# 16-head attention: maxima in pairs of 512 keys, rests that share a buffer, turned maxima in the score ring

**Profile.** How to read it: one execution, slowest core, us unless ns; L and a number is a source line. 1 busy time by engine, 2 the same in 40 slices (tenths; PEclk the granted TensorE clock), 3 DMA queues, 4 the chain that set the end, 5 groups by cost and what they waited for, 6 DMA issues and landing times. The chain is left out here.

```text
span 3644.0 us, 63094 instructions
## 1 busy us (share of the span) xinstructions
PE 3391.9 (93%) x21900; PEld 2020.3 (55%) x21900; DVE 2494.9 (68%) x5808; ACT 1520.4 (42%) x2718; POOL 226.7 (6%) x251
## 2 busy tenths in 40 slices
PE   8979999999999999769977999977999999999999
PEld 5643222222222222258854545546989898989888
DVE  4538888888888888250013444438888888888885
ACT  4534777777777777412211222212222222222221
POOL 0021100000000000030000000000000000000000
PEclk9987999999999999879988999998999999999999
DMA  5687646465554642141120212112000000000000
GB/s 213 240 253 94 82 64 84 67 78 73 74 78 67 85 63 33 52 174 38 37 86 30 90 59 71 60 55 103 9 13 10 12 10 12 10 12 10 12 10 9
DMA packets 144167, 239.79 MB, mean 66 GB/s; under 512 B 22808, under 2 KB 100224, under 8 KB 143488
## 3 DMA queue, kind: packets, MB, share of 16 engines
q1 hardware_dynamic: 134768, 220.67, 28.6%
q0 software_dynamic: 4608, 12.59, 1.1%
q10 hardware_dynamic: 4624, 4.46, 0.4%
HBM read 170.38 MB, written 66.86 MB: 65 GB/s over the span
## 5 line engine op out<-in xcount | busy, mean ns | idle before, releaser
L656 DVE TENSOR_REDUCE at_pmax<-at_psm 128x2 f32<-128x800 f32 (+1 forms) x1024 | 968.1, 986 | 115.8 <-PE at_psm L504 94.0
L597 ACT ACTIVATE ring<-at_pss 128x512 f32<-128x512 f32 (+1 forms) x1664 | 865.2, 600 | 302.6 <-PE at_pss L518 298.3
L518 PE MATMUL at_pss<-at_qs,at_ks 99*128 99x512 bf16 (+1 forms) x1664 | 506.8, 386 | 8.0 <-ACT ring L597 6.5
L1659 PE MATMUL mt_psd<-mt_xl,mt_key_in 128*128 128x128 f32 x4096 | 491.1, 278 | 2.3 <-DMA mt_key_out<-m_out 2.3
L1659 PEld LDWEIGHTS mt_psd<-mt_xl,mt_key_in 128*128 128x128 f32 x4096 | 469.7, 193 | 3.7 <-DMA mt_key_out<-m_out 2.4
L1685 PE MATMUL mt_psu<-mt_key_out,mt_g 128*128 128x256 f32 x2048 | 447.4, 379 | 1.3 <-DVE mt_g L1895 1.3
L526 PE MATMUL at_pso<-ring,at_vw 128*32 128x512 f32 (+1 forms) x3328 | 444.1, 606 | 0.0
L1685 PEld LDWEIGHTS mt_psu<-mt_key_out,mt_g 128*128 128x128 f32 x2048 | 386.7, 190 | 52.6 <-DVE mt_g L1895 1.4
L502 PE MATMUL at_psm<-at_ks,at_qs 64*128 64x400 bf16 (+1 forms) x1024 | 340.1, 347 | 42.6 <-DVE at_pmax L656 18.9
L502 PEld LDWEIGHTS at_psm<-at_ks,at_qs 64*128 64x128 bf16 x1024 | 88.8, 93 | 467.0 <-DVE at_pmax L656 312.7
L504 PE MATMUL at_psm<-at_kh,at_qh 64*128 64x400 bf16 (+1 forms) x1024 | 339.8, 347 | 0.0
(11 more groups left out here) (218 smaller groups left out, 3781.7 us busy)
## 6 DMA issues: line engine op xcount, KB each, us to landing
at_ks<-k_dram SPq DMA_DIRECT2D x192, 200.1 KB, 6.7
k_dram<-pj_kp SPq DMA_DIRECT2D x24, 800.5 KB, 5.5
v_dram<-pj_v SPq DMA_DIRECT2D x8, 1664.0 KB, 9.1
at_vd<-v_dram SPq DMA_DIRECT2D x32, 416.0 KB, 10.7
pj_ctx<-ctxT SPq DMA_DIRECT2D x8, 1601.0 KB, 11.7
at_kh<-k_dram SPq DMA_DIRECT2D x128, 100.1 KB, 5.6
aw_ctxT<-ctxT SPq DMA_DIRECT2D x8, 1601.0 KB, 7.2
at_qs<-q_dram SPq DMA_DIRECT2D x192, 64.0 KB, 7.0
```

The costliest lines, as they stand in the source:

```text
L518: nc.tensor.matmul(ps_s[0:r, (NST * g + n) % SBANKS, :], ks[:, g, j, kt * P:kt * P + r], qs[:, g, j, :], start=True, stop=True).then_inc(s ...
L597: nc.scalar.activation(pr[0:r, (NST * g + n) % PRING, :], ps_s[0:r, (NST * g + n) % SBANKS, :], ACT.Exp, scale=SCALE).then_inc(expd, 1)
L656: nc.vector.tensor_reduce(pmax[:, 2 * p:2 * p + 2, q, c:c + 1], ps_m[:, n % MBANKS, :, 0:MSPANS[c][1]], AX.X, ALU.max).then_inc(m_red, 1)
L1659: ins = nc.tensor.matmul(ps_d[:, j % 2, y * P:y * P + P], key_in[:, k, j * YB + y, :], xl[:, s, k, :], start=k == 0, stop=k == KC - 1)
```

**Old kernel.**

| what | us |
|---|---|
| time, median of 3 runs | 3645.14 (3643.07 to 3645.18) |
| the profiled execution, its own time | 3645.8 |
| its span in the profile | 3644.0 |
| PE busy in the span | 3391.9 (93%) |
| DVE busy | 2494.9 (68%) |
| ACT busy | 1520.4 (42%) |
| PE busy between 400 and 1200 us (of 800) | 776.0 |
| DVE busy there | 701.0 |
| ACT busy there | 590.2 |

**Reference program.**

```python
v = (values @ Wv.T).reshape(N, -1, H, Dh)      # N = 8, 1601 keys, H = 16, Dh = 16
k = (keys @ Wk.T).reshape(N, -1, H, Dh)
q = (query @ Wq.T).reshape(N, -1, H, Dh)       # 512 queries, layer-normalized
energy = jnp.einsum('nqhd,nkhd->nhqk', q, k)
attn = jax.nn.softmax(energy / jnp.sqrt(jnp.float32(EMBED_DIM)), axis=3)
out = jnp.einsum('nhql,nlhd->nqhd', attn, v).reshape(N, -1, H * Dh)
return out @ Wo.T + bo
```

**Modification.** The keys are taken in three spans of 512, and the 65 that are left of all four query tiles go side by side into one buffer (four short matmuls for each of the two heads), with one reduction: 24 + 2 = 26 pairs a unit, two in each of the 13 steps. The turned maxima move from a pairs' buffer to a slot of the score ring, which gets one place more per unit. The pieces of the inverse on VectorE stand ahead of the reductions 14, 16 and 18 and no longer of 17, 18 and 22. VectorE's loop over units is written out.

```diff
@@ -339,27 +339,36 @@
     SLOTS = G
     PRING, SBANKS, MBANKS = 8, 3, 2
     NST = KT * HG
-    MSPANS = [(a, n) for a, n in spans(KEYS - 1, 400)]
-    MSPANS = [(0, 401)] + [(a + 1, n) for a, n in MSPANS[1:]]
-    NM = len(MSPANS)
-    max_jobs = [(p, q, c) for p in range(HG // 2) for q in range(QT) for c in range(NM)]
+    MSPAN = 512
+    NFULL, REST = KEYS // MSPAN, KEYS % MSPAN
+    NM = NFULL + 1
+    max_jobs = [(p, q, c) for p in range(HG // 2) for q in range(QT) for c in range(NFULL)]
+    max_jobs += [(p, None, NFULL) for p in range(HG // 2)]
     SCALE = 1.0 / float(D) ** 0.5
     UNITS = B * G
     NLOAD = 2 * len(Q_PART) + 2 * MAX_PARTS
-    INVERT_IN, INVERT_AT = 3, (17, 18, 22)
+    INVERT_IN, INVERT_AT = 3, (14, 16, 18)
     TURN_AT = 10
-    THREE = (2, 3, 5, 7, 8, 11, 13)
     BETWEEN = 3
     NJ = len(max_jobs)
-
-    def pairs_at(kt):
-
-        return {BETWEEN: 1 if kt == TURN_AT else 2, "values": int(kt in THREE)}
-
-    EARLY = sum(sum(pairs_at(kt).values()) for kt in range(TURN_AT, KT + 1))
-    order = iter([*range(EARLY, NJ), *range(EARLY)])
-    plan = {kt: {place: [next(order) for _ in range(n)] for place, n in pairs_at(kt).items()} for kt in range(1, KT + 1)}
-    assert next(order, None) is None
+    PER_STEP = NJ // KT
+    assert NJ == PER_STEP * KT and QT * REST <= MSPAN
+    EARLY = PER_STEP * (KT + 1 - TURN_AT)
+    TURN_BEHIND = TURN_AT * HG
+
+    def jobs_at(kt):
+
+        first = (kt - 1) * PER_STEP + EARLY
+        return [n % NJ for n in range(first, first + PER_STEP)]
+
+    def score_slot(u, n):
+
+        return (1 + u * (NST + 1) + n + (n > TURN_BEHIND)) % SBANKS
+
+    def turn_slot(u):
+
+        return ((u - 1) * (NST + 1) + TURN_BEHIND + 2) % SBANKS if u else 0
+
     with Stage(nc, "at") as st:
         ks, qs = st.sb("ks", [STACK, SLOTS, HG, KEYS], BF16), st.sb("qs", [STACK, SLOTS, HG, S], BF16)
         kh, qh = st.sb("kh", [P, SLOTS, HG // 2, KEYS], BF16), st.sb("qh", [P, SLOTS, HG // 2, S], BF16)
@@ -383,7 +392,10 @@
         v_wide, v_dense_used, v_ones = sem("at_v_wide"), sem("at_v_dense_used"), sem("at_v_ones")
         s_mm, expd, pv = sem("at_scores"), sem("at_exp"), sem("at_pv")
         m_mm, m_red, m_all, m_turned, m_parts, m_in = (sem(f"at_max_{n}") for n in ("mm", "red", "all", "turned", "parts", "in"))
-        turned_at = ps_m[0:HG * QT, 1, 0, 0:P]
+
+        def turned_at(u):
+            return ps_s[0:HG * QT, turn_slot(u), 0:P]
+
         own, acc_out, o_ready, o_stored, ones, inverted = (
             sem(f"at_{n}") for n in ("own", "acc_out", "o_ready", "o_stored", "ones", "inverted"))
@@ -491,31 +503,39 @@
                 def max_product(b, g, u, n):
                     p, q, c = max_jobs[n]
-                    a, w = MSPANS[c]
+                    a = c * MSPAN
                     if n == 0:
                         pe.wait_ge(kq_in[g], b * 16 * NLOAD + 16 * NLOAD)
-                    if n == 1:
-
-                        pe.wait_ge(m_parts, u + 1)
                     pe.wait_ge(m_red, u * NJ + n + 1)
-                    nc.tensor.matmul(ps_m[:, n % MBANKS, 0, 0:w], qs[0:MAX_ROWS, g, 2 * p, q * P:q * P + P],
-                                     ks[0:MAX_ROWS, g, 2 * p, a:a + w], start=True, stop=True)
-                    nc.tensor.matmul(ps_m[:, n % MBANKS, 1, 0:w], qh[MAX_ROWS:2 * MAX_ROWS, g, p, q * P:q * P + P],
-                                     kh[MAX_ROWS:2 * MAX_ROWS, g, p, a:a + w], start=True, stop=True).then_inc(m_mm, 1)
+                    for q, to, w in [(x, x * REST, REST) for x in range(QT)] if q is None else [(q, 0, MSPAN)]:
+                        nc.tensor.matmul(ps_m[:, n % MBANKS, 0, to:to + w], qs[0:MAX_ROWS, g, 2 * p, q * P:q * P + P],
+                                         ks[0:MAX_ROWS, g, 2 * p, a:a + w], start=True, stop=True)
+                        ins = nc.tensor.matmul(ps_m[:, n % MBANKS, 1, to:to + w],
+                                               qh[MAX_ROWS:2 * MAX_ROWS, g, p, q * P:q * P + P],
+                                               kh[MAX_ROWS:2 * MAX_ROWS, g, p, a:a + w], start=True, stop=True)
+                    ins.then_inc(m_mm, 1)
                 def turn_max(u):
                     pe.wait_ge(m_all, u + 1)
-                    nc.tensor.transpose(turned_at, nmax[:, :], t["ident"][:, :]).then_inc(m_turned, 1)
+
+                    if u:
+                        pe.wait_ge(expd, (u - 1) * NST + TURN_BEHIND + 2)
+                    nc.tensor.transpose(turned_at(u), nmax[:, :], t["ident"][:, :]).then_inc(m_turned, 1)
                 def scores(u, g, n):
                     kt, j = n // HG, n % HG
                     r = key_rows(kt)
-
-
-                    pe.wait_ge(expd, u * NST + n + 1 + (SBANKS - 1 if g == n == 0 else 0))
-                    nc.tensor.matmul(ps_s[0:r, (NST * g + n) % SBANKS, :], ks[:, g, j, kt * P:kt * P + r], qs[:, g, j, :],
+                    behind = n - TURN_BEHIND
+
+                    if behind == 3:
+                        pe.wait_ge(m_parts, min(u + 1, UNITS - 1) + 2)
+                    elif u == 0 and n == 2:
+                        pe.wait_ge(m_parts, 2)
+                    else:
+                        pe.wait_ge(expd, u * NST + n + 1 + (behind in (1, 2)))
+                    nc.tensor.matmul(ps_s[0:r, score_slot(u, n), :], ks[:, g, j, kt * P:kt * P + r], qs[:, g, j, :],
                                      start=True, stop=True).then_inc(s_mm, 1)
                 def values(u, g, n):
@@ -539,11 +559,11 @@
                     u = b * G + g
                     nxt, over = ((b, x) if x < G else (b + 1, x - G) if b < last else None for x in (g + 1, g + 2))
-                    def maxima(place, kt):
+                    def maxima(kt):
                         ahead, v = (nxt, u + 1) if kt < TURN_AT else (over, u + 2)
                         if ahead is not None:
-                            for n in plan[kt].get(place, ()):
+                            for n in jobs_at(kt):
                                 max_product(ahead[0], ahead[1], v, n)
                     for kt in range(1, KT + 1):
@@ -551,30 +571,33 @@
                             pe.wait_ge(ones, nxt[1] + 1)
                             pe.wait_ge(m_in, u * 48 + 97)
                         for j in range(HG):
-                            maxima(j, kt)
+                            if j == BETWEEN:
+                                maxima(kt)
                             if kt < KT:
                                 scores(u, g, kt * HG + j)
                             elif nxt is not None:
                                 scores(u + 1, nxt[1], j)
-                        if nxt is not None and kt == TURN_AT:
-                            turn_max(u + 1)
+                            if kt == TURN_AT and j == 0 and nxt is not None:
+                                turn_max(u + 1)
                         if kt == 1:
                             pe.wait_ge(v_wide, u + 1)
                             pe.wait_ge(acc_out, u + 1)
                         for j in range(HG):
                             values(u, g, (kt - 1) * HG + j)
-                        maxima("values", kt)
                 last = B - 1
                 for n in range(NJ):
                     key_product(n)
                     max_product(0, 0, 0, n)
-                max_product(0, 1, 1, 0)
-                turn_max(0)
-                for n in range(1, EARLY):
+                for n in range(NJ, MH * len(halves)):
+                    key_product(n)
+                for n in range(MBANKS):
                     max_product(0, 1, 1, n)
                 pe.wait_ge(k_out, len(halves))
+                turn_max(0)
+                for n in range(MBANKS, EARLY):
+                    max_product(0, 1, 1, n)
                 first_scores(0, 0)
                 for b in range(B):
                     for g in range(G):
@@ -594,7 +617,7 @@
                         act.wait_ge(pv, u * NST + n + 1)
                         act.wait_ge(s_mm, u * NST + n + 1)
-                        nc.scalar.activation(pr[0:r, (NST * g + n) % PRING, :], ps_s[0:r, (NST * g + n) % SBANKS, :],
+                        nc.scalar.activation(pr[0:r, (NST * g + n) % PRING, :], ps_s[0:r, score_slot(u, n), :],
                                              ACT.Exp, scale=SCALE).then_inc(expd, 1)
                 def sums_out(u):
@@ -640,8 +663,8 @@
                     dve.wait_ge(m_turned, u + 1)
                     dve.wait_ge(m_in, u * 48 + 1)
-                    me.then(nc.vector.tensor_copy(mpart[:, 0, :], turned_at))
-                    me.then(nc.vector.tensor_tensor(mrest[:, 0, :], turned_at, mpart[:, 0, :], ALU.subtract))
+                    me.then(nc.vector.tensor_copy(mpart[:, 0, :], turned_at(u)))
+                    me.then(nc.vector.tensor_tensor(mrest[:, 0, :], turned_at(u), mpart[:, 0, :], ALU.subtract))
                     me.then(nc.vector.tensor_copy(mpart[:, 1, :], mrest[:, 0, :]))
```

(10 more changed lines are left out.)

**After the run.** Run time went down by 1.8%.

| kernel | median us | runs | ratio to before, 95% interval |
|---|---|---|---|
| before | 3644.63 | 3643.07 to 3645.18 (4) | |
| after | 3580.3 | 3579.47 to 3580.84 (4) | 0.9824 [0.9807, 0.9841] |

A forecast was written before the change was run, and what follows sets the result against it. TensorE was taken to set the pace: 33.9 us of steps plus 1.1, 0.4, 0.2 and 0.2 make 35.8 us a unit, 1.6 less, times 32 is 51 us. Predicted 3592 us, range 3562 to 3622 us.

The forecast's parts named there:

- Its sum for a unit: 16-head attention: a unit takes 35.8 us after the change, 1.6 less than 37.4; times 32 is 51 us.
- the inverse: VectorE has no room for two transposes of 702 ns; most turns into waits of TensorE, by estimate 1.1 us a unit.
- the short matmuls: TensorE, one step of each unit: 16 short matmuls with a weight load each cost 0.2 us.
- the turned maxima: They hold a score slot until VectorE has split them, 0.4 us a unit; the transpose itself costs 0.2.
- the plain steps: All 13 become two-pair steps, each 0.09 us longer for 224 more columns: 13 x 2.61 = 33.9 us a unit.
- What costs time before: TensorE sets the pace; a third pair in seven of 13 steps costs 0.52 us, its columns about a third of that.
- The unrolled loop may give a little more: VectorE's loop over units, written out, may save a little more time; no size given.
- The strongest way to the other side: VectorE's longer reductions stall each of 13 steps by 0.27 us: unit 39.3 us, kernel 3706 us; chance of slower 0.05.

**Why the prediction was right.**

The prediction was 3592 us (3562 to 3622), the measured time is 3580.3: right in direction and range, 12 us too slow. The main cause of the 64 us is the one it named: the third pairs of key products that TensorE had to make in seven of a unit's 13 steps are gone, which saves 3.0 us a unit, and 0.9 us come back in the other steps. Its sum for a unit was 35.8 us, measured are 35.3: the inverse was put 0.5 too high and the short matmuls 0.3, the turned maxima 0.1 and the plain steps 0.2 too low, so the errors partly cancelled. (Its own sum gives 3645 - 51 = 3594 us; the last 2 us down to 3592 have no term.) Step by step:

- **What costs time before: right.** It said that TensorE sets the pace, and that a third pair in seven of 13 steps costs 0.52 us, of which its columns are a third, and the rest is standing alone and a wait for a buffer still being reduced. With all reductions of the kernel before cut to half and TensorE's work left alone, a three-pair step fell from 3.04 to 2.80 us and a two-pair step stayed at 2.52: 0.28 us of a third pair are TensorE's own, 0.25 are the wait. That kernel took 3563.1 us. Left unsaid was that in the kernel before VectorE's other work already cost TensorE 0.9 us a unit: 0.49 in the step with the inverse's first piece, 0.40 behind the split of the turned maxima.
- **The main cause of the gain is that these third pairs are gone.** With the 26 pairs, the buffer of the turned maxima and the loop left as before, the kernel took 3590.9 us: 53 of the 64 us. With 32 pairs kept, the turned maxima moved and the loop written out, it took 3646.2 us against 3644.0: nothing. And pulling the two pairs of each step apart, with no matmul added, gave back 52 us (3632.7 us), of which some 36 us are the pairs standing alone and 16 us a step that had three pairs again. So it is the number of *groups* of pairs a unit that counts, beside the pairs.
- **13 steps of 2.61 us: right.** Plain steps of the kernel after last 2.61 to 2.64 us, the first 2.67; with 400 instead of 512 columns in each pair they are 2.52, and the kernel took 3530.1 us.
- **The inverse, 1.1 us a unit by estimate: twice too large.** It costs 0.39 in step 5 and 0.18 in step 7, 0.57 together. The estimate took 1.22 us for each reduction, but in a row they start 1.14 us apart and two end after 2.36, so VectorE has more to spare in a step than the estimate gave it. And a late reduction holds up only the second pair of the next step, which stands 0.23 us behind the first anyway. The second transpose costs less than the first, as the next reduction begins 0.63 us after its start and not 0.74. This is the largest term that was mis-sized: 0.5 x 31 = 16 us.
- **The 16 short matmuls, 0.2 us more: wrong in sign, small.** Two of them at a time, their records begin 0.03 to 0.04 us apart, and step 9 takes 2.53 us, 0.08 less than a plain one, since the pairs of rests stream 520 columns and not 1024.
- **The turned maxima, 0.4 us of wait for a score slot and 0.2 for the transpose: right.** The wait is 0.42 us; step 10 is 0.71 us longer than a plain one. But it is no price of the new place: with the turned maxima in a pairs' buffer a pair waits 0.49 us there instead.
- **"The unrolled loop may give a little more": it gave 9.6 us,** 3590.9 against 3581.2 us with the turned maxima still in a pairs' buffer. This was the one term without a size. It shortens the waits behind VectorE's small operations, and not only with 26 pairs: with 32 pairs, the loop written out and the turned maxima moved, step 5 fell from 3.01 to 2.83 us and step 11 from 2.92 to 2.81, which step 10 lost again.
- **The strongest way to the other side did not come:** it had the longer reductions end too late in every step, for 0.27 us each. Two take 2.36 us in a step of 2.62, and TensorE waits for reductions only in the two steps with pieces of the inverse. The Trainium skill, "VectorE: DVE Perf Modes", lists a reduction at the plain rate of one element a cycle only ("The perf-mode tier table") and the engine's clock as 0.96 GHz ("Specifications"). The trace agrees: 224 more elements took 1219 - 985 = 234 ns, 1.04 ns each.

That the turned maxima no longer hold a pairs' buffer is worth 0.9 us with the loop written out (3581.2 against 3580.3 us, ranges 3579.9 to 3582.2 and 3579.5 to 3580.8), too little to be told from nothing. VectorE's wait of 1.24 us a unit looked large, but there TensorE had other work: with the turned maxima moved and 32 pairs kept the wait grew to 1.5 us and the time stayed. Not tried were the old places of the inverse's pieces and of the turn with 26 pairs; what moving them was worth stays open. The step lengths bound it: nothing of the third pairs' 3.0 us lies in the steps that these places touch.

**What to carry to other kernels.**

Count how often an engine changes between kinds of work, not only its instructions: equal columns in fewer, fuller groups gave 2 us of 37 here. Where two buffers carry a faster and a slower engine, a third item in a step waits for its buffer; check that the slow engine's work of one step, items in a row, fits into the fast engine's step, and count its side jobs too: here they fall to the fast engine as waits once its reductions nearly fill the step. An idle time in the profile is a gain only if the engine that sets the pace waits there too. And where the ends of records are modelled, read what a wait costs from the distance of repeated starts: the waits on record showed 0.5 us a unit where 2.6 were lost.

**What the runs showed of the hardware beside.**

- A pair of 512-column matmuls alone between other matmuls took 0.33 to 0.39 us to the next one, two together 0.54 us; apart, the same two pairs cost a step 0.16 us more (2.78 against 2.62).
- Reductions in a row started 1.14 us apart at 1024 elements, with recorded lengths of 1219 ns, and 0.91 us apart at 800, with 985: each recorded length is some 0.08 us above the pace.
- Matmuls of 65 columns on the two halves of the rows, two at a time and with a weight load each, followed one another after 0.03 to 0.04 us within one buffer.
- VectorE's loop, with waits against registers, cost 9.6 us over 30 turns, 0.3 us a turn, without showing as busy time: 0.07 to 0.10 us in each of three steps. From the transpose to the next instruction it took 0.82 us and not 0.74, from the reciprocal 0.36 and not 0.28.
